# Third cross layer of a recommendation tower: the contraction in two 64-row halves, four units in one go

## The diff under test

`x0_diag` holds 4 samples in place of 8 on each partition: rows 0 to 63 of a unit hold its samples 0 to 3, rows 64 to 127 its samples 4 to 7. Each unit is contracted by two products of 64 rows x 160 columns in place of one of 128 rows x 320. The eight products of a group run in one go after block 38 of the next group, into `p_cross`, `p_x1` and `p_top` (3, 3 and 2 products of 160 columns); the two halves that are paired write different banks. They wait until the sums of `p_x1` have been read, and layer 1 and the next use of the banks wait for the evictions. ScalarE builds 4 pieces of the diagonal in place of 8 for a group, at blocks 6, 12, 18 and 24, and empties the three banks by four copies behind block 39. Layer 3 and the tower move to blocks 42 to 72.

```diff
     J = P // D
     U = P // J
+    JH, PH = J // 2, P // 2
     UG = U // GRP
     FB = F + 1
     H1, H2 = W_top1.shape[1], W_top2.shape[1]
...
     LAG, COPY_LAG = 1, 1
-    CONTRACT_AT = ((2, 8, 14, 20), (56, 62, 68, 74), (82, 88, 94, 100), (122, 128, 134, 140))
+    CONTRACT_AT = 38
     X0R_COPY_AT = 84
     HALVES = 2
+    CROSS_OUTS = 4
     L3_FIELDS = 4
-    L3_AT = tuple(26 + 2 * i for i in range(-(-F // L3_FIELDS)))
-    TOP1_AT, TOP2_AT, TOP3_AT = (50, 51, 53, 54), (61, 63), 70
-
-    DIAG_AT = ((22, 25, 28, 31), (75, 76, 77, 79), (101, 102, 104, 105), (142, 144, 147, 149))
+    L3_AT = tuple(42 + i for i in range(-(-F // L3_FIELDS)))
+    TOP1_AT, TOP2_AT, TOP3_AT = (56, 57, 59, 60), (65, 67), 72
+
+    DIAG_AT = (6, 12, 18, 24)
     GATHERS_FROM = 10
     PER_UNIT = 3
     BEFORE_FIRST = 24
...
-        x0_diag = sb("x0_diag", [P, UG, J, FB])
+        x0_diag = sb("x0_diag", [P, UG, JH, FB])
...
                     gather_waits(c + 2)
                 pool.wait_ge(joined, JOINS * n + 4)
-                wait(pool, cross_summed, UG * (group(c, g) - 1))
+                wait(pool, cross_summed, group(c, g) - 1)
                 pool.tensor_tensor(x2T[:, g % 2, u, :], blocks[:, 1, 0, :], blocks[:, 1, 1, :],
                                    ALU.add).then_inc(joined, 1)
...
             dve.memset(x0R[:, :, F:FB], 1.0).then_inc(ones_set, 1)
             dve.wait_ge(ident_ready, 2)
-            dve.reduce_sum(own_sample[:], ident[:].rearrange("p (j d) -> p j d", d=D), AX.X).then_inc(setup_done, 1)
+            dve.reduce_sum(own_sample[:], ident[:].rearrange("p (h j d) -> p j h d", j=JH, d=D), AX.XY).then_inc(setup_done, 1)
             dve.reduce_sum(own_shift[:], ident[:, 0:R1].rearrange("p (f k) -> p k f", k=KK),
                            AX.X).then_inc(setup_done, 1)
             dve.wait_ge(setup_done, 2)
...
                                           scale=x0R[:, UG * g + u, BF * b + i:BF * b + i + 1])
                 last.then_inc(scaled, 1)
-            def diag(c, g, part):
-                if g % 2 == 0 and part == 0:
-
-                    act.wait_ge(x0R_in[g // 2], 16 * (c + 1))
-                for j in range(J // 4 * part, J // 4 * (part + 1)):
-                    act.activation(x0_diag[:, :, j, :], x0R[:, UG * g:UG * (g + 1), :], ACT.Copy,
-                                   scale=own_sample[:, j:j + 1]).then_inc(diag_ready, 1)
-
-            def cross_out(c, g, units):
-
-                for u in units:
-
-                    act.wait_ge(cross_summed, UG * group(c, g) + u + 1)
-                    at = J * (UG * g + u)
-                    act.activation(cross[:, :, at:at + J],
-                                   p_cross[:, 0:J * FB].rearrange("p (j f) -> p f j", f=FB),
-                                   ACT.Copy).then_inc(cross_ready, 1)
+            def diag(c, g, j):
+                act.activation(x0_diag[:, :, j, :], x0R[:, UG * g:UG * (g + 1), :], ACT.Copy,
+                               scale=own_sample[:, j:j + 1]).then_inc(diag_ready, 1)
+
+            def cross_out(c, g):
+
+                act.wait_ge(cross_summed, group(c, g) + 1)
+                at = J * UG * g
+                to = cross[:, :, at:at + J * UG].rearrange("p f (u h j) -> p h f u j", h=2, j=JH)
+                from_cross, from_x1, from_top = (bank[:, 0:n * JH * FB].rearrange("p (u j f) -> p f u j", u=n, f=FB)
+                                                 for bank, n in ((p_cross, 3), (p_x1, 3), (p_top, 2)))
+                act.activation(to[:, 0, :, 0:3], from_cross, ACT.Copy).then_inc(cross_ready, 1)
+                act.activation(to[:, 1, :, 1:4], from_x1, ACT.Copy).then_inc(cross_ready, 1)
+                act.activation(to[:, 1, :, 0:1], from_top[:, :, 0:1], ACT.Copy).then_inc(cross_ready, 1)
+                act.activation(to[:, 0, :, 3:4], from_top[:, :, 1:2], ACT.Copy).then_inc(cross_ready, 1)
             def r3_out(c):
                 act.wait_ge(top_summed, top_use(c, 0) + 1)
...
                 first = c == 0
                 for k in range(GRP):
-                    if t in CONTRACT_AT[k] and (k or not first):
-                        cross_out(*before(c, k), (CONTRACT_AT[k].index(t),))
+                    if t == GB * k + CONTRACT_AT and (k or not first):
+                        cross_out(*before(c, k))
                 if not first:
                     if t == L3_AT[-1]:
                         r3_out(c - 1)
...
                                 x1_out(*after(c, g))
                         evacuate(c, t - LAG)
                         rows_out(c, t - COPY_LAG)
-                        if t in DIAG_AT[g]:
-                            diag(c, g, DIAG_AT[g].index(t))
+                        if k in DIAG_AT and (c or g):
+                            diag(*before(c, g), DIAG_AT.index(k))
                 if not (c == 0):
                     act.wait_ge(out_stored, 16 * c)
             def end():
-                cross_out(LASTC, GRP - 1, range(UG))
+                for j in range(JH):
+                    diag(LASTC, GRP - 1, j)
+                cross_out(LASTC, GRP - 1)
                 r3_out(LASTC)
                 h1_out(LASTC)
                 h2_out(LASTC)
...
         @block.tensor
         def _(pe):
-            def contract(c, g, units):
-
-                for u in units:
-                    n = unit(c, g, u)
-                    if u == 0:
-
-                        pe.wait_ge(diag_ready, J * (group(c, g) + 1))
-
-                    pe.wait_ge(joined, JOINS * (n + 1))
-                    wait(pe, cross_ready, n)
-                    pe.matmul(p_cross[:, 0:J * FB], x2T[:, g % 2, u, :],
-                              x0_diag[:, u, :, :].rearrange("p j f -> p (j f)"),
-                              start=True, stop=True).then_inc(cross_summed, 1)
+            def contract(c, g, l1_of):
+
+                pe.wait_ge(diag_ready, JH * (group(c, g) + 1))
+                pe.wait_ge(joined, JOINS * (unit(c, g, UG - 1) + 1))
+                pe.wait_ge(top_evac, top_use(c, 0))
+                pe.wait_ge(parts_ready, l1_of)
+                wait(pe, cross_ready, CROSS_OUTS * group(c, g))
+                for u, halves in enumerate((((p_cross, 0), (p_top, 0)), ((p_cross, 1), (p_x1, 0)),
+                                            ((p_cross, 2), (p_x1, 1)), ((p_top, 1), (p_x1, 2)))):
+                    for half, (bank, at) in enumerate(halves):
+                        if bank is p_top and half == 0:
+
+                            pe.wait_ge(top_half_summed, group(c, g) + 1)
+                        rows = slice(PH * half, PH * (half + 1))
+                        last = pe.matmul(bank[:, JH * FB * at:JH * FB * (at + 1)], x2T[rows, g % 2, u, :],
+                                         x0_diag[rows, u, :, :].rearrange("p j f -> p (j f)"),
+                                         start=True, stop=True)
+                        if bank is p_top and half == 1:
+                            last.then_inc(top_half_summed, 1)
+                last.then_inc(cross_summed, 1)
             def layer3(c, fields):
                 for f in fields:
                     if f == 0:
-                        pe.wait_ge(cross_ready, U * (c + 1))
+                        pe.wait_ge(cross_ready, CROSS_OUTS * GRP * (c + 1))
                         pe.wait_ge(filter3_in, 16)
                         pe.wait_ge(top_evac, top_use(c, 0))
                     last = pe.matmul(p_top[:, 0:P], w3[:, f, :], cross[:, f, :], start=(f == 0), stop=(f == F - 1))
...
                 first = c == 0
                 for k in range(GRP):
-                    if t in CONTRACT_AT[k] and (k or not first):
-                        contract(*before(c, k), (CONTRACT_AT[k].index(t),))
+                    if t == GB * k + CONTRACT_AT and (k or not first):
+                        contract(*before(c, k), group(c, k) + (1 if is_last(c, k) else 2))
                 if not first:
                     if t in L3_AT:
                         at = L3_FIELDS * L3_AT.index(t)
...
                 if t == 0:
                     wait(pe, parts_ready, group(c, g))
+                    wait(pe, cross_ready, CROSS_OUTS * (group(c, g) - 2))
                 pe.wait_ge(low_ready, n + 1)
                 r = rows(t)
...
                         between(c, GB * g + k)
             def end():
-                contract(LASTC, GRP - 1, range(UG))
+                contract(LASTC, GRP - 1, GRP * CHUNKS)
                 layer3(LASTC, range(F))
                 for part in range(M1):
                     top1(LASTC, part)
```

More of the change, by code:

```diff
@@ L139, in build_cin_tower @@
         ident = sb("ident", [P, P])
-        own_sample = sb("own_sample", [P, J])
+        own_sample = sb("own_sample", [P, JH])
         own_shift = sb("own_shift", [P, KK])
@@ L220, in build_cin_tower @@
         cross_summed = sem("cross_summed")
+        top_half_summed = sem("top_half_summed")
         cross_ready = sem("cross_ready")
@@ L391, in load_x0R @@
```

(2 more changed lines are left out.)

## The computation

```python
e = stack([tbl_f[ids[:, f]] for f in range(39)], axis=1)      # [1024, 39, 16] = x0
xk = x0
for W in (f0, f1, f2):                                        # [39 * (39 or 128), 128]
    z = einsum('bfd,bgd->bfgd', x0, xk).reshape(b, f * g, d)
    xk = einsum('bpd,pm->bmd', z, W)
    outs.append(xk)
z = sum(concatenate(outs, axis=1), axis=-1)                   # over d: [1024, 384]
h = relu(concatenate([z, dense_ctx], 1) @ W_top1 + b_top1)
h = relu(h @ W_top2 + b_top2)
y = h @ W_top3                                                # [1024, 1]
```

## Baseline

| | |
|---|---|
| time, median of 3 (lowest to highest) | 1348.24 us (1347.85 to 1348.69) |
| the profiled execution: its time, its span | 1348.6 us, 1346.8 us |
| TensorE matmul (PE) busy | 1247.0 us, 93% |
| TensorE weight load (PEld) busy | 985.7 us, 73% |
| VectorE (DVE) busy | 1180.9 us, 88% |
| ScalarE (ACT) busy | 862.3 us, 64% |
| of it, the copies that build the diagonal (256 of 128x160) | 94.4 us |
| GpSimd (POOL) busy | 1059.0 us, 79% |
| chain that ended last | DVE 36%, PE 33%, issue 13%, POOL 11%, ACT 3% |
| granted clock of TensorE, mean | 0.995 |

### Its profile

One profiled execution on the slowest core, in us unless ns is written; L12 is line 12 of the kernel. 1 busy time (PEld: TensorE's weight loads), 2 busy tenths in 40 slices (PEclk: granted clock), 3 DMA queues, 4 the chain that ended last, 5 costly groups with the idle time before them and its releaser, 6 DMA issues.

```text
span 1346.8 us, 21658 instructions
## 1 busy us (share of the span) xinstructions
PE 1247.0 (93%) x5752; PEld 985.7 (73%) x5752; DVE 1180.9 (88%) x3489; ACT 862.3 (64%) x2765; POOL 1059.0 (79%) x958
## 2 busy tenths in 40 slices
PE   0079999999999999999999999999999999999997
PEld 0057777787778877787777877788777877788776
DVE  1269999988999899988999889998999889998981
ACT  1137776657766687657676577666876577665772
POOL 7758878888888878888888888888788887655562
PEclk9989999999999999999999999999999999999998
DMA  7752422213222242212422232222422132211000
GB/s 219 171 116 69 91 78 63 72 56 76 58 65 69 62 94 70 68 42 56 95 72 64 57 76 73 52 67 62 99 69 64 47 62 82 72 60 60 7 1 1
DMA packets 146064, 95.54 MB, mean 71 GB/s; under 512 B 110720, under 2 KB 119478, under 8 KB 145510
## 3 DMA queue, kind: packets, MB, share of 16 engines
q1 hardware_dynamic: 134788, 89.01, 23.8%
q0 software_dynamic: 9984, 2.58, 2.8%
q10 hardware_dynamic: 1168, 2.56, 0.5%
HBM read 86.43 MB, written 10.79 MB: 72 GB/s over the span
## 4 chain that ended last, share of the span: by engine, by line
DVE 36%; PE 33%; issue 13%; POOL 11%; ACT 3%; SPq 2%; DMA 1%; DVEq 0%; POOLq 0%; ACTq 0%
DVE scaled_y L625 27%; PE p_y L927 7%; PE p_y L928 7%; PE p_y L929 7%; POOL emb L466 6%; PE p_top L839 5%; DVE prod L570 4%; DVE prod_low L582 4%; ACT scaled_y L699 2%; PE p_cross L828 1%; POOL scaled_y L484 1%; POOL scaled_y L480 1%; ACT x_diag L708 1%; POOL scaled_y L476 1%; PE p_x L908 1%
## 5 line engine op out<-in xcount | busy, mean ns | idle before, releaser
L625 DVE SCALAR_TENSOR_TENSOR scaled_y<-p_y,x0R,scaled_y 128x128 f32<-128x128 f32 x2944 | 803.1, 339 | 72.1 <-PE p_y L929 55.1
L699 ACT ACTIVATE scaled_y<-p_y,x0R 128x128 f32<-128x128 f32 x2048 | 582.6, 377 | 172.2 <-PE p_y L929 163.1
L927 PE MATMUL p_y<-w_high,x_high 128*128 128x512 f32 (+1 forms) x1280 | 551.8, 431 | 21.4 <-DVE scaled_y L625 16.0
L929 PE MATMUL p_y<-w_high,x_low 128*128 128x512 f32 (+1 forms) x1280 | 499.6, 390 | 0.0
L928 PE MATMUL p_y<-w_low,x_high 128*128 128x512 f32 (+1 forms) x1280 | 499.3, 390 | 0.0
L466 POOL DMA_INDIRECT emb<-in_tbl,ids_sb x273 | 287.3, 1052 | 78.2 <-issue 67.9
L927 PEld LDWEIGHTS p_y<-w_high,x_high 128*128 128x128 f32 x1280 | 241.6, 189 | 131.1 <-DVE scaled_y L625 72.5
L677 ACT ACTIVATE prod_high<-prod 128x512 fp32r<-128x512 f32 (+2 forms) x224 | 143.2, 639 | 238.7 <-DVE prod L570 233.1
L929 PEld LDWEIGHTS p_y<-w_high,x_low 128*128 128x128 f32 x1280 | 241.1, 188 | 51.8
L928 PEld LDWEIGHTS p_y<-w_low,x_high 128*128 128x128 f32 x1280 | 243.0, 190 | 44.8
L484 POOL TENSOR_TENSOR scaled_y<-scaled_y 128x512 f32<-128x512 f32 x128 | 192.8, 1506 | 40.7 <-DVE scaled_y L625 27.4
(11 more groups left out here) (58 smaller groups left out, 770.6 us busy)
## 6 DMA issues: line engine op xcount, KB each, us to landing
pair_b<-x_twice SPq DMA_DIRECT2D x32, 702.0 KB
pair_b<-x_twice SPq DMA_DIRECT2D x32, 468.0 KB
pair_a<-x_twice SPq DMA_DIRECT2D x32, 234.0 KB
pair_b<-x_twice SPq DMA_DIRECT2D x32, 234.0 KB
x_twice<-emb SPq DMA_DIRECT2D x64, 78.0 KB, 3.8
emb<-in_tbl,ids_sb POOLq DMA_INDIRECT x273
pair_b<-x_twice SPq DMA_DIRECT2D x32, 88.0 KB
x_rows<-emb_df ACTq DMA_DIRECT2D x8, 312.0 KB, 3.8
```

The source lines that it names most:

```text
L625: dve.scalar_tensor_tensor(total, p_y[k % YBANKS][:, i * P:(i + 1) * P], x0R[:, UG * g + u, f:f + 1], total, ALU.mult, ALU.add).then_inc(s ...
L699: last = act.activation(scaled_y[:, n % RING, a, i, :], p_y[k % YBANKS][:, i * P:(i + 1) * P], ACT.Copy, scale=x0R[:, UG * g + u, BF * b + ...
L927: pe.matmul(bank, x1_high[:, g % 2, columns], high, start=True, stop=False)
L929: pe.matmul(bank, x1_low[:, g % 2, columns], high, start=False, stop=True).then_inc(y_ready, 1)
```

## A guess before measuring

The prediction took VectorE to bound some stretches and TensorE those from layer 3's start at block 26, some 67 us. Gains of 3.4 us x 8 chunks = 27, plus 2 in the tail, minus 18 at boundaries, gave 11: 1337 us, range 1318 to 1357.

## On the chip

The kernel now needs 2.5% more time.

| | before | after |
|---|---|---|
| time, median of 4 (lowest to highest) | 1348.05 us (1347.33 to 1348.69) | 1381.2 us (1379.28 to 1382.97) |
| ratio, 95% interval | | 1.0248 (1.0235 to 1.0261) |
| span of the profiled execution | 1346.8 us | 1380.3 us (its time 1382.11 us) |

What follows compares the result with a forecast made beforehand.

Steps and rivals of the forecast that it cites:

- A gain of 2.2 us a chunk: Group 1's four contractions, at blocks 56 to 74, leave TensorE's full stretch for blocks 38 and 78: 4 x 0.54 = 2.2 us.
- A gain of 0.6 us a chunk from a denser layer 3: Layer 3, packed into fewer blocks, leaves more blocks running at VectorE's pace: 0.6 us a chunk.
- The halves run side by side, 0.27 us a unit: In TensorE's contractions, if both 64-row parts overlap, a unit takes about 0.27 us, half of 0.54; otherwise still 0.54.
- A gain of 0.6 us a chunk from half the copies for the diagonal: ScalarE builds half the diagonal pieces; little is on the path, only the 0.6 us VectorE lacks from 680 to 700 us.
- A hole of 1 us at a group's boundary: ScalarE's four copies, 1.8 us, delay block 40; VectorE idles about 1 us at two or three boundaries a chunk: 18 us lost.
- A gain of 2 us in the tail: At the kernel's end, four evictions no longer alternate with four products: 2 us saved.
- The strongest way to slower: The 64-row halves run one after the other and the boundary hole grows to 2 us: 1364 us; slower given 0.27.

## Review

### Why the prediction was wrong

**The main cause.** The change moves work of TensorE from a stretch where TensorE had slack into the one where it sets the pace. Cut both traces at the reduction of layer 1's sums (r_part, at block 35 of every group), and call "group 1" the stretch from block 35 of group 0 to block 35 of group 1, and so for the others. Layer 3 of a chunk needs the contraction of the chunk's last group. That contraction went from blocks 2 to 20 of the next chunk to block 38, so layer 3, which ran from block 26, can't begin before; 20 of its 39 products, 0.22 us each or 4.45 us, leave group 0 and join group 1. Group 1 went from 44.50 to 48.10 us in each of seven chunks, 25.5 of the 33.5 us by which the span grew (it is less than 4.45 us a chunk because four whole contractions and one block of layer 2 left the stretch, and the halves and a wait came in); group 0 didn't get shorter (38.35 and 38.34 us). Three runs show it: with layer 3 and the tower alone moved late in the old kernel, group 1 took 48.02 us; with the last group contracted early again and layer 3 back, group 1 took 42.87 us and the kernel 1357.8 us; with 19 of the 39 products left out, group 1 took 43.92 us and the kernel 1351.2 us.

**The second part.** Moved alone, the late layer 3 made the old kernel only 14 us slower (1362.5 us), because the other stretches gave time back: 8.5 us in the groups 0, 2.0 us in the groups 2 and 3.0 us at the end. After the change these did not shrink but grew, by 1.3, 5.2 and 1.9 us. That the halves in one go take this back is shown by the traces of that run and of the kernel after; why they do is shown only in part, below.

**Step by step.**

- *A gain of 2.2 us a chunk, because the four single contractions of group 1 leave the full stretch for blocks 38 and 78, outside the part with layer 3.* This step failed. The gain was there to be had: in the run with the last group contracted early, group 1 holds no contraction and is 1.6 us shorter than before the change (42.87 and 44.50 us). But block 38, to which the last group's contraction went, lies inside group 1 too: the 1.29 us of its eight products and 0.56 us of waiting for r_part use up nearly all of the 2.16 us that went out. Group 1 was 48.02 us with whole contractions and late layer 3, and 48.10 us with the halves.
- *A gain of 0.6 us a chunk from a denser layer 3.* This is the step that decided the sign: the move cost 3.5 us in every group 1 (44.50 to 48.02 us when it was made alone). The prediction had the full stretch begin with layer 3 at block 26 and last 67 us, so that layer 3 lay inside it before and after. In the trace of before, VectorE's waits for TensorE run from 891.9 to 937.4 us, 46 us, and begin 9 us behind the first product of layer 3. Half of layer 3 had been done in group 0 at a cost of 1.1 us, not 4.45: without it that group took 37.22 us in place of 38.35. Density is no matter: with layer 3 in every second block, at the same side of block 38, the kernel took 1380.6 us.
- *The halves run side by side, 0.27 us a unit.* Right in kind, 0.32 us a unit in size (1.29 us for four units, against 2.16). The Trainium skill, in "TensorE: Matmul & The Clock Gate", section "The mechanism" of Part 3, says that tiles of the array can hold different weights and compute different outputs, and that those in different row groups overlap. The trace agrees, with starts 0.01 to 0.04 us apart and 0.6 of the time.
- *A gain of 0.6 us a chunk from half the copies for the diagonal.* Not found: group 3, where VectorE waited 0.62 us for ScalarE before, is 36.65 us before and 36.62 after. VectorE waits for ScalarE 0.2 us there at most now, but 0.3 us for TensorE.
- *A hole of 1 us at a group's boundary because ScalarE's copies delay block 40, 18 us in all.* The holes are there, 0.31 and 0.52 us in group 0, but not for that reason: with the copies put behind block 40, ScalarE still waited 2.32 us for TensorE's block 40 at the start of group 2, and the hole there stayed at 0.46 us. Ahead of that block TensorE has the eight products, and in group 0 a wait of 1.92 us for r_part before them. Nor are the holes all new: VectorE stood still for 3.2 us in groups 3, 0 and 2 of a chunk before (0.62, 1.02 and 1.55) and for 2.1 us after (0.49, 0.82 and 0.79). In group 0 they account for 0.82 of the 1.12 us by which the group is longer than with late layer 3 and whole contractions (38.34 and 37.22 us, there without a hole). No run took them away, so their price is not shown.
- *Group 2, which the prediction did not count.* It is 0.87 us longer than before the change: holes 0.76 us shorter, VectorE's work 1.63 us longer. The growth is in its products of two SBUF tiles, five of which take 0.97 to 1.63 us while an add of GpSimd runs, against two of 1.02 and 1.40 us before. No run tested this; it is read from the traces.
- *A gain of 2 us in the tail.* The other way: from the last r_part to the end it is 61.2 us in place of 59.3. The granted clock of TensorE was low there, 0.63 over 14 us of after (1350 to 1364 us) and 0.66 over 10 us of before (1320 to 1330 us); by estimate that is 5.2 and 3.4 us of TensorE's time at full speed, a difference about as large as the whole 1.9 us. With layer 3 alone moved late the clock stayed at 1.00 to the end and the tail took 56.3 us. What the products and copies themselves gave there is not shown.
- *The strongest way to slower, halves that run one after the other, 1364 us.* They don't; the time went beyond it by another way, one that the prediction had counted as a small gain.

How much is layer 3 and how much the halves in one go depends on the order: layer 3 moved late costs 14 us and the halves in one go a further 19; the halves in one go at three of four boundaries, with layer 3 in its old place, cost 10 us (1357.8 us, with early products in group 0 that neither kernel has) and the rest a further 23.

### What to carry to other kernels

Work of an engine costs little only in the stretches where another engine sets the pace; here the same 4.45 us of TensorE's work cost 1.1 us in one stretch and 3.5 us in the next. Before moving a step, follow what depends on it, and see into which stretch that goes. Cut the trace at a mark that comes once a period and compare the lengths of the pieces: two averages of 90 and 93% for TensorE hid that one group of four had grown by 3.6 us. A saving in busy time (TensorE 7 us, ScalarE 31 us here) says nothing until it is found on the stretch that waits for it.

### What the runs showed of the hardware

VectorE's products of two SBUF tiles took 0.68 us with no add of GpSimd beside them and longer with one, here 1.95 us. Two such products and the add, in group 0 of after, from the timelines of VectorE and GpSimd:

```profile
898.84 0.68 DVE L585 TENSOR_TENSOR prod_low<-prod,prod_high 117x512 fp32r<-117x512 f32 x1
...
902.11 1.95 DVE L585 TENSOR_TENSOR prod_low<-prod,prod_high 117x512 fp32r<-117x512 f32 x1
```
```profile
902.21 1.30 POOL L479 TENSOR_TENSOR scaled_y<-scaled_y 128x512 f32<-128x512 f32 x1
```

The second is longer by 1.27 us, about the 1.30 us of the add. The Trainium skill, "SBUF — State Buffer", section "SBUF: two separate sides", says that a VectorE operation with two SBUF inputs and a GpSimd operation that reads SBUF exclude each other for a whole instruction; the trace agrees. Which products meet an add can shift with a change of schedule: in group 2, where VectorE's instructions are the same in number, those products took 1.6 us more after the change than before.

The granted clock of TensorE fell to 0.5, the lower of its two levels (1.2 GHz), at four places in the middle of after (near 234, 395, 555 and 575 us), where before has none between 100 and 1300 us. One of them, for some 3.3 us (0.11 x 15 / 0.5):

```profile
385.00:400.00 15.00, 13.08 (x61) 10.30 (x60) 12.62 (x41) 8.89 (x31) 12.93 (x14) 0.89 0.11 31
```

TensorE had waited 1.92 us for r_part there and then run some ten of the sixteen records of the 64-row products at full speed. Near 575 us it fell behind a wait of 1.82 us for VectorE, with no 64-row product near. Two executions of after with a mean clock of 0.989 took 1382.1 and 1383.0 us, two with 0.995, as in the profiled execution of before, took 1379.3 and 1380.3 us: by that the clock is some 3 of the 33 us.
